# A graph network in three rounds: the products of the first round's third group, in two halves

**Trace summary.** How to read it: one execution, slowest core, us unless ns; L and a number is a source line. 1 busy time by engine, 2 the same in 40 slices (tenths; PEclk the granted TensorE clock), 3 DMA queues, 4 the chain that set the end, 5 groups by cost and what they waited for, 6 DMA issues and landing times. The chain is left out here.

```text
span 6333.6 us, 103877 instructions
## 1 busy us (share of the span) xinstructions
PE 4779.4 (75%) x19579; PEld 2479.1 (39%) x19579; DVE 2971.8 (47%) x8393; ACT 1536.1 (24%) x5110; POOL 4552.1 (72%) x4760
## 2 busy tenths in 40 slices
PE   7577777777777777888788887886777777777776
PEld 6333333333333353444444444443333333333333
DVE  5666666666666663333333333333444444444443
ACT  3222222222222241111111111111222222222222
POOL 2577777777777747777777777776777777777775
PEclk9788888888888858888888888887888888888888
DMA  7444444444444464444444444443444444444443
GB/s 217 125 131 133 131 132 132 132 132 133 130 133 132 130 194 123 124 125 123 125 123 125 124 125 125 125 125 103 130 132 130 130 131 130 130 132 131 130 132 106
DMA packets 470937, 832.58 MB, mean 131 GB/s; under 512 B 158357, under 2 KB 298082, under 8 KB 470882
## 3 DMA queue, kind: packets, MB, share of 16 engines
q0 software_dynamic: 226480, 627.90, 34.9%
q1 hardware_dynamic: 199984, 165.11, 8.9%
q10 hardware_dynamic: 44418, 38.94, 2.0%
HBM read 773.37 MB, written 58.13 MB: 131 GB/s over the span
## 5 line engine op out<-in xcount | busy, mean ns | idle before, releaser
L734 POOL DMA_INDIRECT work<-table,idx x4689 | 4459.3, 951 | 1598.1 <-issue 1300.0
L1107 PE MATMUL wide<-work,hots 128*64 128x256 f32 (+1 forms) x9378 | 2934.4, 467 | 787.2 <-DMA work<-table,idx 568.4
L1107 PEld LDWEIGHTS wide<-work,hots 128*64 128x64 f32 x9378 | 1434.0, 165 | 2010.8 <-issue 1482.1
L1733 DVE TENSOR_TENSOR sums<-sums,wide 128x128 f32 x782 | 225.7, 289 | 2040.1 <-PE wide L1123 1909.5
L840 ACT ACTIVATE group_sums<-wide 64x256 f32<-64x256 f32 (+1 forms) x1173 | 445.3, 380 | 1928.6 <-PE wide L1112 1917.5
L1112 PE MATMUL wide<-heads 64*64 64x256 f32 (+1 forms) x2346 | 871.4, 456 | 0.0
L1720 DVE TENSOR_SCALAR hots<-wide,rel_cols,heads 128x64 f32<-128x64 f32 x3126 | 812.2, 338 | 102.3 <-DVE sums L1733 99.7
L1123 PE MATMUL wide<-ident,group_sums 64*128 64x64 f32 x2346 | 383.1, 243 | 131.6 <-ACT group_sums L840 107.7
L1112 PEld LDWEIGHTS wide<-heads 64*64 64x64 f32 x2346 | 246.2, 147 | 578.1 <-issue 578.1
L1549 DVE TENSOR_TENSOR work<-work,wide 128x1024 f32<-128x1024 f32 x391 | 465.6, 1219 | 9.4 <-ACT wide L866 1.3
L1123 PEld LDWEIGHTS wide<-ident,group_sums 64*128 64x128 f32 x2346 | 231.4, 137 | 430.0 <-issue 414.8
(11 more groups left out here) (209 smaller groups left out, 2941.7 us busy)
## 6 DMA issues: line engine op xcount, KB each, us to landing
heads<-table SPq DMA_DIRECT2D x1173, 64.0 KB
work<-table,idx POOLq DMA_INDIRECT x4689
heads<-rel_flat SPq DMA_DIRECT2D x130, 192.0 KB, 3.3
table<-work SPq DMA_DIRECT2D x48, 264.0 KB, 2.1
table<-heads ACTq DMA_DIRECT2D x129, 96.0 KB
heads<-table SPq DMA_DIRECT2D x129, 96.0 KB, 2.5
out<-heads ACTq DMA_DIRECT2D x129, 96.0 KB
work<-in_x SPq DMA_DIRECT2D x48, 256.0 KB, 3.0
```

The lines of the kernel that those rows point to most:

```text
L734: pool.indirect_dma_start(gathered(blk.slot, widths[r])[0:blk.rows, c, 0:row_widths[r]], None, tables[r], bass.IndirectOffsetOnAxis(ap=idx ...
L1107: mm = pe.matmul(banks[2 + half][0:WINDOW, 0:widths[r]], hot[blk.slot][0:rows, c * WINDOW:(c + 1) * WINDOW], gathered(blk.slot, widths[r]) ...
L1733: dve.tensor_tensor(win, win, new, ALU.add).then_inc(R[r]["added"], 1)
```

**Starting point.**

- median of 3 executions: 6334.61 us (6331.67 to 6338.67)
- the profiled execution: 6335.45 us
- its span in the profile: 6333.6 us
- PE (TensorE matmul) busy: 4779.4 us (75%)
- POOL (GpSimd) busy: 4552.1 us (72%)
- DVE (VectorE) busy: 2971.8 us (47%)
- ACT (ScalarE) busy: 1536.1 us (24%)
- mean granted TensorE clock: 0.829 of full speed
- indirect gathers, all three rounds: 4689, 951 ns each on POOL

**Reference program.**

```python
# first round
h = einsum('ni,hio->hno', x, W)                     # 8 heads of 32
edge_attn = leaky_relu(attn_src[:, src] + attn_dst[:, dst], 0.2)
edge_attn_exp = exp(edge_attn - max(edge_attn))
attn_sum = segment_sum(edge_attn_exp.T, dst)
out = segment_sum(edge_attn_exp / (attn_sum[dst].T + 1e-10) * h[:, src], dst)
x = layernorm(x + out + x)
# second and third round: h @ W and
agg = segment_sum(w[:, None] * h[src], dst)         # then + b, leaky, next layer, layernorm
```

**Modification.** The function that adds up a group is split: the head waits for the bank and does the group's first two chunks, the tail does the other two and the loops. In the first round's step for a block, the head of its third group now stands at the end of that step, and only the tail is left behind the next block's maximum. The groups 0 and 1, and the two later rounds, call head and tail in one piece.

```diff
+        EARLY_CHUNKS = 2
...
-            def sum_group(r, blk, q):
+            def sum_chunks(r, blk, q, chunks):
                 half, rows = (blk.slot + q) % 2, blk.rows
-                at_least(pe, R[r]["group_copied"], blk.group + q - 1)
-                for c in range(q * GROUP, q * GROUP + blk.sizes[q]):
+                for c in chunks:
                     mm = pe.matmul(...)
+
+            def sum_head(r, blk, q):
+                at_least(pe, R[r]["group_copied"], blk.group + q - 1)
+                sum_chunks(r, blk, q, range(q * GROUP, q * GROUP + EARLY_CHUNKS))
+
+            def sum_tail(r, blk, q):
+                half, rows = (blk.slot + q) % 2, blk.rows
+                sum_chunks(r, blk, q, range(q * GROUP + EARLY_CHUNKS, q * GROUP + blk.sizes[q]))
                 if r == 0 and q == 0:
                     pe.wait_ge(self_scaled, blk.b + 1)
...
                 mm.then_inc(R[r]["group_done"], 1)
+
+            def sum_group(r, blk, q):
+                sum_head(r, blk, q)
+                sum_tail(r, blk, q)
...
                 if last:
-                    q = len(last.sizes) - 1
-                    pe.wait_ge(scaled, last.group + q + 1)
-                    sum_group(0, last, q)
+                    sum_tail(0, last, len(last.sizes) - 1)
...
                 sum_scaled(1)
                 for q in range(len(blk.sizes) - 2 if blk else 0):
                     turn_group(0, blk, q)
+                if blk:
+                    q = len(blk.sizes) - 1
+                    pe.wait_ge(scaled, blk.group + q + 1)
+                    sum_head(0, blk, q)
```

**After the run.** New time over old: 0.9936, so faster.

| | before | after |
|---|---|---|
| median of 4 executions each | 6334.4 us | 6295.19 us (6288.95 to 6298.21) |
| ratio | | 0.9936, 95% interval 0.9919 to 0.9953 |
| the profiled execution | 6335.45 us | 6288.95 us |
| its span | 6333.6 us | 6287.1 us |
| mean granted TensorE clock | 0.829 | 0.820 |

The account below looks back on a forecast made before the run. The prediction took GpSimd's gather issue in the first round as the bound, with waits for the own-node product beside it. Taking 47 us of waits off 6334.6 us gave 6288 us, with 6264 to 6320 holding it 8 times in 10.

Parts of the forecast that it names:

- the first round goes at the pace of the gathers: First round, GpSimd queue: 957 ns gathers plus 0.30 us gaps, about 15.1 us per block of twelve; blocks take about 15.6.
- four early matmuls fit into TensorE's pause ahead of the transpose of the maxima: First round, TensorE: about 1.0 us of work in a 1.87 us pause, so the maximum should not be late.
- The feared way to slower: Lower clock: early matmuls need 1.85 us, delaying the maxima's transpose some 0.3 us in 130 blocks; about 6370 us; slower 0.04.
- the eight products behind the maximum run at half pace: After the maximum, TensorE: eight matmuls take 3.69 us, against 1.98 us warm, because TensorE idled 1.87 us and again later.
- the chain from the maxima to the free rows gets 1.85 us shorter: First round, third group: four matmuls remain behind the maximum, some 1.85 us or less, so the loop shortens about 1.85 us.
- the gain is capped by the waits beyond the regular gaps: First round, GpSimd: nearly every wait beyond the regular gap vanishes, about 0.66 us each, and no more, as gathers go back to back.
- the wait that would vanish: First round, gathers' idle time: 41 us from a quiet stretch, 70 us over the whole round; 47 us taken off.
- the later rounds keep their time: Rounds after the first: they keep their code and their time.

**Why the prediction was right, and which term was too large.**

The main cause of the measured gain: in the first round GpSimd issues a gather every 1.25 us (the regular gap between two is 0.30 us), and a block of twelve took no less than about 15.1 us in any run. In the kernel before, eight slow matmuls stood between the next block's maximum and the product of the own nodes (the loops), which sets the rows of a block's third group free. So these rows often came free a little after GpSimd was ready to gather into them, and from 320 to 2150 us its idle time was 41.1 us beyond the regular gaps. With the change it is 8.4 us, a block takes 15.10 us instead of 15.42, and 130 blocks times 0.32 us is 41 us, against 39 us between the medians (6334.4 to 6295.2 us, ratio 0.9936 with an interval of 0.9919 to 0.9953).

Point by point:

- That the first round goes at the pace of the gathers, and that the only thing beside it is the wait for the product of the own nodes: right, and shown from both sides. With the last two chunks of each third group left out of the sums, and nothing done early, the whole gain came (ratio 0.9926); with the early products done but all four chunks multiplied again behind the maximum, none of it came (0.9994).
- That four early matmuls fit into TensorE's pause ahead of the transpose of the maxima: right in most steps. They take 1.11 us at the quick pace; the pause was 2.10 us in the mean and is 0.93, and TensorE still waits for the maxima in 93 of 121 steps. The feared way to slower, a maximum held back, was not seen: VectorE waited for the late transpose 2.0 us in all, in 7 steps. Even with all four chunks early, where VectorE waited 17.8 us for it in 30 steps, the kernel kept the gain (0.9933).
- That the eight products behind the maximum run at half pace because TensorE idled before the transpose of the maxima, and again before the column of the maximum: not shown for the first pause. With early products in it, thrown away, the pause was 1.06 us, and the eight still took 3.60 us in the mean against 3.66. The forecast did not hang on this, as it took the products left behind the maximum at the slow pace anyway.
- That the chain from the maxima to the free rows gets 1.85 us shorter: it got 6.03 less 3.70, or 2.3 us, shorter, mostly as some of the four remaining products now run at the quick pace (1.51 us in the mean; 2.03 us is the slow pace, 1.11 the quick one). The mis-sizing does not matter, as the gain was used up sooner: with one chunk early and a chain only 1.05 us shorter the kernel was as fast (6293.4 us, ratio 0.9924).
- That the gain is capped by the waits beyond the regular gaps: right. The size was a bit high, 47 us where 39 were measured (30 to 51 by the interval of the ratio). The term that was too large is the wait that would vanish: 47 us, from 41 us that a quiet stretch gave and 70 us of surplus in the whole round. In the profiles this surplus fell from 70.5 to 34.0 us, so 36.5 us of waits vanished. A single wait at the start of the round makes 25.1 us of what stays (25.41 less 0.30), and the change leaves it as it was (25.32 us after). Most of the rest, some 7 us, is no wait at all: the regular gap is nearer to 0.305 us than to 0.30, also in the kernel with two chunks left out, where no gather waited. The prediction took that as a wait that would vanish. That the forecast came so near owes something to luck. From the first gather to the last the profiled round got 41.7 us shorter, and 5.1 of these are gathers that took 954 ns instead of 957, which the prediction did not have; no run shows why, and the kernel with the early products thrown away had 955 ns and no gain.
- That the later rounds keep their time: right. The first round's last gather came 44.6 us earlier (41.7 for the shorter round and 2.9 for an earlier first gather), the span got 46.5 us shorter, so 1.9 us are left for all that follows. The profiled execution after was the fastest of its four, hence more than the 39 us between the medians.

A gather's row on GpSimd ends before its data has landed: in the timeline before, a block's last gather ended at 1205.86 us, and VectorE, which needs the rows, went on at 1207.80:

```profile
1204.91 0.95 POOL L734 DMA_INDIRECT work<-table,idx  x1 [0.30 <-issue]
...
1207.80 0.26 DVE L1523 TENSOR_TENSOR score<-work,leaky 128x96 f32<-128x96 f32 x1 [2.89 <-DMA work<-table,idx]
```

The Trainium skill says why (Perfetto Trace Analysis, "DMA Instruction — SWDGE (GPSIMD)"): the profiler takes as the end the moment when the last descriptor, the order to a DMA engine for one piece of the transfer, has been written, and not the end of the transfer. So the 1.25 us are the pace of issue. Over 320 to 2150 us the DMA engines were busy for a share of 0.49 before and 0.51 after, so before the change they had room for more; what sets the 1.25 us no run shows.

**What to carry to other kernels.**

When an engine is issue-bound and now and then waits for a buffer, the prize is at most its idle time beyond the regular gap. Take it from a quiet stretch and not from the whole stage with its start, and count only gaps that are clearly longer than the regular one: 34.6 of 41.1 us here, as some ns of rounding in each of 1424 gaps add up. A cut of the buffer's chain that exceeds the longest such wait got all of it here (1.05 us against 0.92 us), and larger cuts got nothing more. Look for the cut where the releasing instruction stands behind a wait that it does not need, and put part of its work ahead of that wait. To tell the shorter chain from the filled pause, leave the work out without filling the pause, and fill the pause without shortening the chain.

**What the runs showed of the hardware.**

Filling a pause did not keep TensorE at its quick clock. The rows give a stretch, its length, the busy time of PE, PEld, DVE, ACT and POOL in it, the granted clock, the DMA share and GB/s. In this step before the change the eight products behind the maximum fall in the third stretch:

```profile
1203.90:1207.00 3.10, 2.88 (x13) 1.40 (x13) 0.87 (x4) 0.38 (x3) 2.49 (x3) 1.00 0.58 152
1207.00:1211.10 4.10, 0.86 (x6) 0.58 (x6) 2.09 (x9) 1.21 (x5) 2.94 (x4) 1.00 0.53 151
1211.10:1215.30 4.20, 4.20 (x11) 1.81 (x10) 3.78 (x7) 1.77 (x7) 3.22 (x4) 0.59 0.39 108
```

After the change, from the early products on:

```profile
1209.60:1210.80 1.20, 1.14 (x6) 0.47 (x4) 0.00 (x0) 1.17 (x6) 0.90 (x2) 1.00 0.42 115
1210.80:1215.30 4.50, 0.60 (x5) 0.32 (x5) 1.89 (x8) 0.30 (x2) 3.54 (x4) 0.87 0.58 165
1215.30:1218.80 3.50, 3.50 (x8) 1.49 (x8) 3.31 (x6) 1.77 (x7) 2.63 (x3) 0.50 0.38 98
1218.80:1221.80 3.00, 3.00 (x10) 1.51 (x9) 2.97 (x4) 0.55 (x2) 2.10 (x3) 0.65 0.45 125
```

The clock is at its full level, 2.4 GHz, through most of the little-used stretch, and at the half level, 1.2 GHz (0.50), in the work after it. After the change it fell already some 1.2 us before the end of the little-used stretch (an estimate from the 0.87: 2 x 0.13 x 4.5 us). The slow time did not go with the moved work: here it reaches on into the eight products of the next block's first group, which take 3.03 us instead of 2.01; first before, then after:

```profile
1215.31 2.01 PE L1107 MATMUL wide<-work,hots 128*64 128x265 f32 x8
```

```profile
1218.81 3.03 PE L1107 MATMUL wide<-work,hots 128*64 128x265 f32 x8
```

Over 320 to 2150 us the granted clock went from 0.83 to 0.80, the mean of a product from 479 to 489 ns, and with the two chunks left out the clock was 0.76, with TensorE at its least work. In these two kernels GpSimd set the pace, and the slower products cost nothing. The Trainium skill (TensorE: Matmul & The Clock Gate, "What's actually happening") says that the low level is the default and that activity lifts it; these rows agree, as the low level follows the stretch with the least work. The early products did not prevent it: with them thrown away and the eight kept behind the maximum, those eight took 3.60 us in the mean, against 3.66 without them.

The gather itself took 957 ns in the mean before and 954 after, with 2% more gathers in the same time: GpSimd's pace of issue did not suffer from the slightly higher DMA share (0.51 against 0.49).
